# Another interleaving of two layers' work on four engines of one core, and the PSUM banks that follow from it

### What is the reference?

```python
def step(carry, inp):
    W, bb = carry
    xq_c, xk_c, xv_c = inp
    lr = sigmoid(einsum('bhkc,hcd->bhkd', xk_c, theta) + tb)
    eta = token_eta * (BASE_LR * lr / HD)
    Z1 = xk_c @ W + bb
    mu = Z1.mean(-1, keepdims=True)
    std = sqrt(Z1.var(-1, keepdims=True) + EPS)
    x_hat = (Z1 - mu) / std
    y = g * x_hat + be
    grad_output = y - (xv_c - xk_c)
    gxh = grad_output * g
    grad_x = (HD * gxh - gxh.sum(-1, keepdims=True) - x_hat * (gxh * x_hat).sum(-1, keepdims=True)) / (HD * std)
    dW = einsum('bhkc,bhkd->bhcd', eta * xk_c, grad_x)
    db = (eta * grad_x).sum(-2, keepdims=True)
    Wn, bn = (W - dW, bb - db)
    Zq = xq_c @ Wn + bn
    mu2 = Zq.mean(-1, keepdims=True)
    std2 = sqrt(Zq.var(-1, keepdims=True) + EPS)
    out = xq_c + g * ((Zq - mu2) / std2) + be
    return ((Wn, bn), out)
```

### What was edited?

The strings of all four engines and the list of banks are replaced by others with the same letters in the same numbers. No instruction's operands, no buffer and no semaphore wait is touched in the code; which product lands in which bank follows the new list. In the diff, lines of ACT, DVE and BANKS between those shown are left out.

```diff
 ORDERS = {
-    "PE": ("11001101101000111001101100101010011011100010010p0rks0lkqasl0b1qa010dkklbea1d1leabk1q0bdlfkefla0dqkqea10bolkff1bdoqaekl"
-           "d11eab1qq1b1fdlk00ead0k1lbf0ea01db0lofqqkaed0lb1fk1aedol0bqk0fam0fblkdeqoqae001qm0kfdlb0ea011dlfbqae01dqofb1e1fdoe1f0f"
-           "mmo1mrkkla00lqbmma0k110dlkb1laeq1debka1d0blqqfaekdlqfaeq1k0bof10ldfbkaeql11dmmba1e11kqo1blkd00adf10lbkefqea0d0lbqo1fae"
-           "0kdqkl0fb1eadm0olkbf0ae0lqkdfbqo00eal01qbd0kfemal0dqbf11ae1o01mqbfd1fdee10offmm1ormkkllaa0011bqk00qdlb1ekammld1beka1qd"
-           "0lbkqflea0dqfeak1bolf1qkbd0aeql11fmmodbk1ae1l1bkd1qf00aed10b0l0feakqd0olbkqfea0ldfb1qk1oaed0lmbf0ae0kkqflbd1aeqdq00o0f"
-           "ke0mllba0f11d1qbea1om0fqbd1dfee1of0mm1frklmaqkblbkoaqkdlabldeammqkebqldkabfedklfeaoqlbqdkfeaflbdmmkaoebldqqfkaelmdbfqk"
-           "aekbdlqoabfedlfqeabkdloqakfedblkfaebqmdlokmfeaqbdblfqeaodfqfeodefmmfmommmmmssssssppp"),
+    "PE": ("10111100001110001101101100101010011011100010010ps0rkklkla00qbs11a00dqklblae11deakqb0blfkd1aedfqqbleak0o0l10kd1lfbbfea1"
+           "1dqo1eakbklqd011f0ae0d10blqqkf10aedl0kqboff1laedkbo10aedblk0ma0dlqqbffmeeaq1q00bk0kldofle0ad011bf1oe1a0bqd1dqff0ee1off"
+           "mm1mor1kkqll0a0a1bbmmkkl00dqea1l1dqkbe1ald0bfekmaqqfldoeak0b1ql0bf11dfkaeqm01dlkb1ea11o1lbkd0adl10qkfbf0aeed0lbqqkoffl"
+           "0ead0o1qbk10eadmlb0fae00kkblld10qqfead10qbokff0ame01omm1bdlqea1bd1qd0ffee1off0m11orkkmsllaaqqmb1k00bls00dkessalq11dkba"
+           "eq1d0klblfaemqfdbeapkm010q1oldfk1fbealom1db1aep1d0b1kqq1klff1leas0d0bbkea0dl0ofqq0eadk0fqb1kmllodaea10bbk0dlff0kq11eea"
+           "mdlof00kqq0bla0e0bm1d01fbe1aqqd1ofed10femo1mrkklmmlaqabkkffbodlleadbqqaeqbfkkmldbaedlfkeaoqqbbldfkealfdmmkoaedbqlmpfka"
+           "edblkqqfaelqdbofkaeqdblfeakolbdqfkaebdlfkemaodlbkqqalfedbqsfaemobdqffodeemmffmmommmm"),
-    "ACT": ("001110110010110011100111011000010111100100010100pr0ksl1kaqvsl0qa01vdklkea1vwdleavk101qw0dlkfealvfdqqewawkv0olff111dokq"
-            "eavdlewkaw11qvq100dklfeav00dkl0ewafwvldoqf111kaqevl1000dkfw1aevdol0qwk0amfv0kfld0eqqoav0ewm1qkfdl001wae01vdlqfwaedqwvf"
...
+    "ACT": ("111110000001110001111011000110010111100100010100psk0klra1v0ls1qak0vqdkll0ae1vdeawvwkq0lkfd11aedfvqwqleavwko1lkdl1f1f0a"
+           "evdqwo11eakv00qld11kf00waev0lqqw1dkae00v1fdwlqkff10laevoodk10avewld0akmvwd0lqqffmee0avqq00wkw1kdlfle0avod101wfea1w1ov0"
...
-    "DVE": ("111110001001001100111010110010001111000011011000r0011azbca0z0bca1ez1yazbecy0bc0a1zee1yay0bcz1bcaze11yebaycz111bc00aze1"
...
-            "z01bcya1mze1bcyaez000b11cyme0eyy11rmmazbcazmbcamzebaczyebcayzebmyaczeybcazebcayzebcayzemmbcayzebcayzebcayzebcayzebcayz"
-            "emmbcayzebcyeayzbceymeymmmmmmm"),
+    "DVE": ("111110000100110011001111100100001111110000001100010raz1bca0z0bcea1z1aezyybcbc0aez1ba0ezcyy101bca11e01zbcayzbc011eaeyz0"
...
+           "z10ybamz1cebc0010yaz0bcemmye1111yremayzazbcbcmaezymbaezcbcayzembaymezcbyceazbcayzebcaeyzmbcyazebcaeyzbycazebcyaezmbcaz"
+           "eyybcazmebcyeayzbcmeemyymmmmmm"),
-    "POOL": ("zzzyyzzyyzzyyzzoyzyozyoozyzyzyzyozoyyyoozzzyzyzyyzzyozozyzyyzoyzozyyzyzyzyyyoooozzzyzyzyyzzyzozyoyzyzoyzoyzyzyzyzyooyy"
-             "ozozzzyyzyzyzyzoyzyzooyzzyyzoyzyzoyyzyyooo"),
+    "POOL": ("zzzyzyzzyyzzoyzyyzyoozozzyyzyyzzoyyoyyoozzzyzyzyoyzzzzyyzoyyzyoozzyyyzozzyyoyyoozzzzyyzzyyzoyzyyzzyzooozzyyyzzyyzyoooy"
+           "yzzozyzyzzyyzyzyzyzoooyzyzoyzzyyzyyzoooyyo"),
 }
-BANKS = ("0123456710234567314607321456073562071435620714356207143562071435620714356270143562701435674567456745747546754565746546"
...
+BANKS = ("6543210675432104326107543621360217543062175430621574302615734026157340261537402615374265347532465654754576457567546746"
...
```

More of the change, by code:

```diff
@@ L104 @@
-    "DVE": ("111110001001001100111010110010001111000011011000r0011azbca0z0bca1ez1yazbecy0bc0a1zee1yay0bcz1bcaze11yebaycz111bc00aze1"
-            "bce000ayz10bcy1az0bec0yazembcyamz000b0caezye1101ba1cyezbceay0001yzebc011ymey11mmr10m01amzbac0z0bca1ez1bcaezy1bcyaemz0a"
-            "1ye0zbcy10bcae11zybc111eaz1bc00ayz1beca1z000ybec0yaez0bce0yazymmbmcaz000e0bc0ayez1100b1ycea1zbcya1mze0ybc0mey11ey111r0"
-            "mm01azambc0z0mbcea1z1bcayez0bc0yaez1ea1yzbcy1b0em11aczbcayez111b1c00aezy1bce0001yaz0byca0zbec0ayezmmybcmaze000byc0ae11"
-            "z01bcya1mze1bcyaez000b11cyme0eyy11rmmazbcazmbcamzebaczyebcayzebmyaczeybcazebcayzebcayzemmbcayzebcayzebcayzebcayzebcayz"
-            "emmbcayzebcyeayzbceymeymmmmmmm"),
@@ L110 @@
-    "POOL": ("zzzyyzzyyzzyyzzoyzyozyoozyzyzyzyozoyyyoozzzyzyzyyzzyozozyzyyzoyzozyyzyzyzyyyoooozzzyzyzyyzzyzozyoyzyzoyzoyzyzyzyzyooyy"
-             "ozozzzyyzyzyzyzoyzyzooyzzyyzoyzyzoyyzyyooo"),
-}
-BANKS = ("0123456710234567314607321456073562071435620714356207143562071435620714356270143562701435674567456745747546754565746546"
[L114 to L120, removed]
+    "PE": ("10111100001110001101101100101010011011100010010ps0rkklkla00qbs11a00dqklblae11deakqb0blfkd1aedfqqbleak0o0l10kd1lfbbfea1"
[5 more added lines that the diff above has]
+           "edblkqqfaelqdbofkaeqdblfeakolbdqfkaebdlfkemaodlbkqqalfedbqsfaemobdqffodeemmffmmommmm"),
@@ new lines @@
+    "ACT": ("111110000001110001111011000110010111100100010100psk0klra1v0ls1qak0vqdkll0ae1vdeawvwkq0lkfd11aedfvqwqleavwko1lkdl1f1f0a"
+           "evdqwo11eakv00qld11kf00waev0lqqw1dkae00v1fdwlqkff10laevoodk10avewld0akmvwd0lqqffmee0avqq00wkw1kdlfle0avod101wfea1w1ov0"
+           "dq1dqffemsewws0ff1om1or0kkq1lmmla0vav1kmlk00dqaev11ldqkme1alvwd0fewakqqvfldoeawwkv00lqf1d1f1kaeqvmldk11ea1v0ldkwwoavl1"
+           "00qdf0k0aefvwelwqkqdff01l1aoevd1qo0k1wa0evld0eavkk0fwwlmd0l0qq0ewafvdqkffo01ame10v11modlweaq1v1wdmdqffewe0wssoff101mr0"
+           "k1klloavaqqv0k1l00dkealqv11kwmmdaeq1v0dwkllfaemfvdqeakwvw0q1oldfkf11aelovm1md1weaw110v00kqqkffdlleawv0d1k1eawv0dloqqfa"
+           "e0kvfmq1klld00odavea1ppwwv0k0ffd0lqek0eawv1mldf00wokqqla0ev10mdw1f1e1av0qqm1ddfweos0f1so1wemkrkllawmvaqvffkkodlealvmwd"
+           "qqapevqwfkkldmavedflkeawvqqwldokfealvfdmmwakveodqwlkafevdlqqkfwalvedfqkaoevwmqdlwfkaevldqofwaevkdflkaeomvdwwlkqqavledq"
+           "wffeamwvdoffoqdmeewwmffommmmmm"),
@@ new lines @@
+    "DVE": ("111110000100110011001111100100001111110000001100010raz1bca0z0bcea1z1aezyybcbc0aez1ba0ezcyy101bca11e01zbcayzbc011eaeyz0"
+           "100bc10ayez0y1bc1azbe0camzbceamzyy000becae0z1ybyc0010aze11bceaz0yybc10mmeeyy111m0rm101mazazbcb00acze11bcaezy1beyca0zme"
+           "ay0z1bycb110acze111bcea1z1bcyy00az1bcae0z00meyybc10a0zb0ecyaz0mebcaze00b0yc11eayyz0mb11acmze110bcyeaz0bcmy0e1e0yy110r1"
+           "0mm1amzazbcb00aecz11ybcaezm0ybcaez1ea0yy1bzc011bma0cze111bceyayz1b1c1eay0zb0cea0myzb0c10aez0bcmaze0amyyzbcbc00011eeya0"
+           "z10ybamz1cebc0010yaz0bcemmye1111yremayzazbcbcmaezymbaezcbcayzembaymezcbyceazbcayzebcaeyzmbcyazebcaeyzbycazebcyaezmbcaz"
+           "eyybcazmebcyeayzbcmeemyymmmmmm"),
@@ new lines @@
+    "POOL": ("zzzyzyzzyyzzoyzyyzyoozozzyyzyyzzoyyoyyoozzzyzyzyoyzzzzyyzoyyzyoozzyyyzozzyyoyyoozzzzyyzzyyzoyzyyzzyzooozzyyyzzyyzyoooy"
+           "yzzozyzyzzyyzyzyzyzoooyzyzoyzzyyzyyzoooyyo"),
+}
+BANKS = ("6543210675432104326107543621360217543062175430621574302615734026157340261537402615374265347532465654754576457567546746"
+         "7645764567546754674576457657645647465756746754757457645764567476746547654764765476547647456476546546475476547657456456"
+         "4756475675467564756476456456745674574674567456745674674574657465746574675647464756457645476576746574645674567457645764"
+         "5765765476745765456546746754675467546746756576457645764574545657465746756756476576457645764567564757457467547564576547"
+         "5476576576574567457654765476547654765457657657654574656476457465747645645657465754674674675467546754757647747567674674"
+         "5675674567456746745764567467456754675467464674576574654756475647564764765475475645647647567547564756476457645764675675"
+         "6745674675467465764756475647575645765475465475467457475467567574754547564764576467645675647456467457467545675674546765"
+         "47675467546576574674567567456745674")
```

### What does the profiler show before the change?

One profiled execution on the slowest core, in us unless ns is written; L12 is line 12 of the kernel. 1 busy time (PEld: TensorE's weight loads), 2 busy tenths in 40 slices (PEclk: granted clock), 3 DMA queues, 4 the chain that ended last, 5 costly groups with the idle time before them and its releaser, 6 DMA issues.

```text
span 985.0 us, 27065 instructions
## 1 busy us (share of the span) xinstructions
PE 930.1 (94%) x10918; PEld 708.3 (72%) x10918; DVE 783.2 (80%) x1956; ACT 659.2 (67%) x1247; POOL 332.6 (34%) x434
## 2 busy tenths in 40 slices
PE   6689999999999989899999999999999999999997
PEld 5466566686787776677778776687878766777784
DVE  4845449887978778997889869997888966888884
ACT  3463355799666576698766576699765565787764
POOL 1970002133341421224342322233442332446542
PEclk9689979999999999999999999999999997999999
DMA  9000010000000010000000010000000000000000
GB/s 337 11 2 1 1 43 2 2 2 1 3 1 3 12 44 1 2 2 1 3 13 2 12 34 12 1 3 2 3 12 2 5 19 12 2 3 13 2 2 21
DMA packets 15863, 16.03 MB, mean 16 GB/s; under 512 B 2045, under 2 KB 14333, under 8 KB 15357
## 3 DMA queue, kind: packets, MB, share of 16 engines
q1 hardware_dynamic: 15741, 14.31, 4.7%
HBM read 10.12 MB, written 2.10 MB: 12 GB/s over the span
## 4 chain that ended last, share of the span: by engine, by line
PE 78%; DVE 9%; ACT 8%; issue 2%; DMA 1%; POOL 1%; SPq 0%; POOLq 0%; DVEq 0%; ACTq 0%
PE ps L532 12%; PE ps L593 6%; PE ps L599 6%; PE ps L525 5%; PE ps L587 5%; PE ps L576 5%; PE ps L617 5%; PE ps L507 3%; PE ps L514 3%; PE ps L481 3%; PE ps L472 3%; PE ps L504 2%; PE ps L434 2%; PE ps L398 2%; PE ps L586 1%
## 5 line engine op out<-in xcount | busy, mean ns | idle before, releaser
L1358 POOL TENSOR_TENSOR gbase<-zhat,gamma 128x512 f32<-128x512 f32 x64 | 81.6, 1275 | 320.0 <-DVE scl L1125 312.6
L1366 POOL TENSOR_TENSOR zq_sqq<-zq_sqq,qinv 128x512 f32<-128x512 f32 x64 | 67.9, 1062 | 253.8 <-DVE qinv L1149 253.8
L593 PEld LDWEIGHTS ps<-grad,k_sc 64*65 64x65 f32 x2048 | 67.4, 138 | 22.6 <-issue 19.6
L786 ACT COPY w_sb<-ps 65x1024 f32<-65x1024 f32 x66 | 66.5, 1007 | 23.6 <-PE ps L593 20.0
L532 PEld LDWEIGHTS ps<-w_sb,keys 65*64 65x64 f32 x2048 | 66.2, 139 | 21.3 <-issue 13.0
L532 PE MATMUL ps<-w_sb,keys 65*64 65x64 f32 x2048 | 73.7, 225 | 6.0 <-ACT keys L794 4.4
L593 PE MATMUL ps<-grad,k_sc 64*65 64x64 f32 x2048 | 75.6, 224 | 1.4 <-DVE grad L1143 1.4
L532 PEld LDWEIGHTS ps<-w_sb,queries 65*64 65x64 f32 x2048 | 65.1, 138 | 16.0 <-issue 7.7
L532 PE MATMUL ps<-w_sb,queries 65*64 65x64 f32 x2048 | 72.6, 224 | 3.4 <-DVE feats L1015 1.2
L599 PEld LDWEIGHTS ps<-h,pack_ttt 128*128 128x128 f32 x512 | 64.2, 195 | 12.1 <-issue 6.4
L576 PE MATMUL ps<-pack_ttt,h 128*128 128x512 f32 x128 | 71.0, 642 | 1.9 <-DVE feats L1015 1.3
(11 more groups left out here) (252 smaller groups left out, 2339.3 us busy)
## 6 DMA issues: line engine op xcount, KB each, us to landing
x<-in_x SPq DMA_DIRECT2D x8, 256.0 KB, 3.3
xc<-x SPq DMA_DIRECT2D x16, 128.0 KB, 2.4
out_x<-xc SPq DMA_DIRECT2D x14, 128.0 KB, 2.4
pack_ttt<-in_ttt SPq DMA_DIRECT2D x1, 1216.0 KB
keys<-in_gam_bet_rows SPq DMA_DIRECT2D x1, 1024.0 KB
w_sb<-in_compose SPq DMA_DIRECT2D x1, 1024.0 KB, 9.0
zq_sqq<-in_wmod SPq DMA_DIRECT2D x1, 768.0 KB, 4.7
pack_expert<-in_expert SPq DMA_DIRECT2D x1, 680.0 KB, 15.8
```

Of the source, the lines that this page charges most:

```text
L593: last = mm(bank[2 * f + c][0:C, h * HD:(h + 1) * HD], k_sc[64 * c:64 * c + 64, HH * f + h, :], grad[64 * c:64 * c + 64, h, :], start=Fals ...
L786: nc.scalar.copy(w_sb[:, f, :, :, :].rearrange("p b h d -> p (b h d)"), ps[0:C, 2 * f:2 * f + 2, :].rearrange("p a c -> p (a c)")).then_in ...
L1358: P.tensor_tensor(gbase[:, cols], zhat[:, cols], gamma2[:, cols], ALU.mult).then_inc(S["g_hat"], 1)
L1366: P.tensor_tensor(heads(zq_hat[:, cols]), heads(zq_hat[:, cols]), per_head(qinv[:, hs]), ALU.mult).then_inc(S["zq_ready"], 1)
```

### How long did it take before?

| | |
|---|---|
| time, median of 3 runs | 988.7 us (984.8 to 989.37) |
| span of the profiled execution | 985.0 us |
| TensorE matmul (PE) busy | 930.1 us, 94% |
| TensorE weight load (PEld) busy | 708.3 us, 72% |
| VectorE (DVE) busy | 783.2 us, 80% |
| ScalarE (ACT) busy | 659.2 us, 67% |
| GpSimd (POOL) busy | 332.6 us, 34% |
| PE busy in the first 160 us (layer 0 of pair 0, start of layer 1) | 135.5 us (sum of eight stretches of 20 us) |
| granted TensorE clock, mean | 0.968 |

### Did it help?

Run time went up by 3.0%.

The kernel with the new order takes 1014.69 us (1012.83 to 1020.27, 4 runs) beside 986.77 us of the kernel before: 1.0299 times as long, 95% interval 1.0257 to 1.034. It is 28 us slower.

A forecast was written before the change was run, and what follows sets the result against it. The prediction took TensorE to bound the kernel nearly everywhere. Its terms, 4 us off, 2 us added, 2 us off and 0, summed to -4 us: 984.7 us, between 972 and 1001 us.

The forecast's parts named there:

- TensorE bounds nearly everything: Whole kernel: 930.1 us of TensorE work stay; another order shifts only its 54.9 us idle and stretches at a lower clock.
- The 225.15 us of VectorE in 260 us: Between 540 and 800 us: VectorE's busy time, placed behind TensorE's 253.94 us.
- the woven middle and the last layer 1: Halves of a chunk next to each other give slack to evictions, but little is left to win: 0 us.
- way to the other side: Halves share single buffers, so TensorE waits about 1.5 us in 16 slots: 24 us, 1013 us; slower by over 0.5%: 0.30.
- 4 us off for the wait on the keys' maximum: First layer 0: four steps of the other batch fill TensorE's 7.2 us of waits for the maximum; 4 us off.
- 2 us added for evictions in a row: First layer 0: four steps of one batch in a row wait for ScalarE's evictions; one or two more waits, 2 us added.
- The term for the start of the last pair: At 800 to 820 us, clock 0.75: key products, transposes and two mixing steps now stand there; 2 us off.

### Why was the prediction wrong?

The main cause of the 28 us: in the new order VectorE and GpSimd work from SBUF at the same time far more often, and VectorE's instructions take longer for it. Two of the gradient step's instructions, for example, overlap GpSimd's in 20 and 13 of 64 slots, where it was 12 and 4. VectorE was busy for 827.3 us with the new order and 769.1 us when GpSimd, in place of its three products of a slot, wrote constants for as long a time and read nothing: 58 us of stretched instructions. With the old order the same edit took off only 18 us (783.2 to 765.4). In time, that edit made the new order about 44 us faster (from 1.0299 to 0.9849 times the kernel before) and the old one about 5 us (to 0.9947 times). Less these 5 us, the reads account for 39 us between the medians, and the new order would otherwise have won some 10 to 13 us. Part of that is clock: at the same granted clock (0.982 and 0.983) the new order without the reads won 5 us, which leaves some 33 us for the stretching, the 28 us of loss and these 5 us. Whether the shorter waits brought the higher clock about, no run shows.

Point by point:

- The prediction held that TensorE bounds nearly everything and that an order can only move its idle time. The premise that operation times stay fixed was never written down as one, and it is the step that failed: with no operation changed, VectorE's 1956 instructions took 44 us more (827.3 us, 783.2 before). The 225.15 us of VectorE in 260 us were read as room behind TensorE, but an engine at 87% whose same work takes 5.6% longer (827.3 to 783.2), on the recurrence of the states, sets the pace. VectorE's share of the chain that ended last went from 9% to 37%.
- The prediction put the woven middle and the last layer 1 at 0, since little was left to win there; a loss there stood only in its way to the other side, as TensorE waiting for late results of the paired halves. This was the term of the sum that was mis-sized. The product `zhat` of a slot (L1124), at the first slot of the kernel, came 5.1 us earlier than before (139.88 against 144.98 us); at the first slot of the second pair it came 2.3 us later, of the third 10.2, of the last 20.4 (839.90 against 819.54), and at the last slot 24.3 (974.31 against 949.99). The layer 1 of every pair lost time, that of the third pair the most: from its first to its last `zhat` it took 201.7 us (807.83 less 606.14), 15.5 us more than before. With GpSimd writing constants it was 188.8 us with the new order and 186.7 us with the old one, so this loss went away with the reads.
- The terms for the first layer 0 were 4 us off for the wait on the keys' maximum and 2 us added for evictions in a row. The 7.2 us of waits for the maximum went away, but the wait for the step behind it, the shift of the keys, grew from 1.4 to 5.3 us there, so that some 3 us came off. The new order puts four steps of the other batch in between for one batch and three for the other, not four for both. That the first slot began 5.1 us earlier can't be put down to the order: three traces of the old order, with the same work up to there, began it at 138.61 us (granted clock over the first 140 us 0.95), 144.98 us (0.88) and 146.72 us (0.89), and the new order's 139.88 us came at 0.94.
- The term for the start of the last pair (2 us off) had the right sign and was too small, 5.3 us: from the last `zhat` of the third pair to the first of the last pair it is 32.1 us (839.90 less 807.83), before 37.4 (819.54 less 782.16). The granted clock there is 1.00, where it was 0.75.
- The way to the other side that the prediction named gave 1013 us by TensorE waiting for late results of the paired halves. The number came out near the 1014.69, by another mechanism in the main: TensorE did wait more for the gradient (14.4 us in 15 waits, from 1.4), but this went to 1.0 us with the paired letters left as they are and GpSimd's reads gone. That the number was met is luck. Without the reads the new order, pairs and all, was the faster one; what the pairing brings by itself is not shown.

What was to be seen before: the timeline of the old order already has stretched instructions where the two meet, L1139 (the product of `zhat` in a gradient step) with 0.94 us beside GpSimd's 1.02 us, in place of some 0.68. The Trainium skill, "SBUF — State Buffer", section "Who interferes with whom", states that VectorE shares a pair of SBUF ports with GpSimd, and that a VectorE instruction with two SBUF inputs contends with a GpSimd instruction that reads SBUF and not with one that only writes it; the page's section "Summary: rules for kernel authors" adds that the one which is issued second is blocked until the first finishes. The runs agree: two instructions with two SBUF inputs fell from 835 and 802 to 686 and 705 ns when GpSimd wrote constants in place of its products (681 and 684 ns in those slots where they ran beside such writes alone), and those with one input in PSUM stayed within 3 ns of 691 and 675 ns. The section "Who interferes with whom" has the scaling of one tile from SBUF to SBUF among what can take both ports where its operands allow it, and so can contend with GpSimd. This agrees too, and beside GpSimd's writes as well: two groups of that kind went from 349 and 343 to 431 and 553 ns with the new order, and where GpSimd wrote constants they fell to 376 and 367 ns, not all the way, since beside writes alone such an instruction of the first group's line still took 454 ns (343 ns without an overlap).

All three of GpSimd's products take part. Of the 72 us by which VectorE's instructions are longer where they overlap GpSimd's, 21 us lie beside the scaling of the query result, 20 us beside the product with gamma squared and 19 us beside the scaling of the keys; before, it was 7, 3 and 5 us of 27. Left open: what each of them costs in time of the kernel, and whether some order keeps the paired halves without the meetings. Moving the second half of the gradient step (`c`) ahead of the next slot's `z` in five slots was not it: it took 7.5 us off VectorE's busy time and put 7.8 us of waiting in front of the next step, and the kernel became 9 us slower, at a lower granted clock (0.961 to 0.965).

### What carries over to other kernels?

When a change moves only the order of work, compare each engine's busy time and the mean of each group before and after: if the same instructions take longer, look in the timeline whether they run beside another engine's. Here two engines met at a shared resource, and the waits that followed were only its symptoms. VectorE's work from SBUF and GpSimd's should be laid out as a pair: reductions and instructions that read PSUM beside GpSimd's work, two-operand work and scaling from SBUF to SBUF away from it. In this kernel such reductions and PSUM readers ran beside GpSimd 16 to 36 times each and none was longer. But what is moved away must not leave VectorE idle: here the idle time that came of it was as long as what was won.

### What did the runs show of the hardware that was not expected?

A VectorE instruction that meets GpSimd is recorded as a longer one and not as a wait (1.38 and 1.53 us in place of some 0.68), so that no view of waits shows the cause. Its end lay 0.55 us behind GpSimd's end in both cases of the timeline of the new order, which is most of its own undisturbed time. With two inputs from SBUF it was lengthened only beside GpSimd's reads; scaling one tile from SBUF to SBUF it was lengthened beside GpSimd's writes too (454 ns in place of 343). Taking away the reads of three products took 58 us off VectorE's 827, while GpSimd's own busy time rose by only 8 us (332.6 to 340.4) from the old order to the new one.
